# An image and text layer: first-stage loads reordered and split by columns, and the experts' chances chain moved within a block

### Which function is being tuned?

```python
x5 = concatenate([x, right, left, down, up], axis=-1)       # 16 images 224x224x3, 5 shifted copies
tokens = patchify(x5, 16)                                   # 196 tokens of 3840 features an image
ln = (tokens - mu) * rsqrt(var + 1e-3) * gamma + beta
h = concatenate([ln @ W + b, txt], axis=1)                  # W 3840x192; 128 text tokens follow
h = h + attention(layernorm(h))                             # 12 heads
probs = softmax(layernorm(h) @ router_w.T)                  # 8 experts
topk_probs, topk_idx = top_k(probs, 2)
running = 1 + 0.1 * (probs.sum(axis=0) - 1) + 0.01
balanced = topk_probs / running[topk_idx]; balanced /= balanced.sum(-1)
h = h + sum over both chosen experts of balanced * (silu(h_n @ w1.T) @ w2.T)
```

### What was edited?

The first batch's lines are cut at column 7 of 14 patches into an early part and a rest. SyncE loads the first four rows' early part, then its weight copies, then the other early parts, then the rest under a semaphore of its own; ScalarE issues its weight copies ahead of the neighbour lines. GpSimd, no longer VectorE, zeroes weight copies 2 to 4. The second batch is issued once the sums, the bias and all lines of the first have come. GpSimd's windows from column 7 on wait for the rest. In the experts' loop VectorE runs `goal` and `weigh` ahead of `x_half` and `finish`.

```diff
+        EARLY = GRID // 2
+        EARLY_LINE = (EARLY * PATCH + 1) * CH
-        def load_lines(q, bi, rows=range(0, PATCH, 4)):
+        def load_lines(q, bi, rows=range(0, PATCH, 4), part=slice(0, LINE), landed=None):
...
-                q.dma_start(lines[:, bi, 1 + r0:5 + r0, CH:CH + LINE], own[:, r0:r0 + 4, :]) \
-                    .then_inc(lines_in[bi], 16)
+                q.dma_start(lines[:, bi, 1 + r0:5 + r0, CH + part.start:CH + part.stop], own[:, r0:r0 + 4, part]) \
+                    .then_inc(lines_in[bi] if landed is None else landed, 16)
...
+        REST_LANDED = 16 * 4
+        def wait_clear(q, s):
+            if s < 2:
+                q.wait_ge(shift_clear, s + 2)
+            else:
+                q.wait_ge(more_clear, s - 1)
...
-            load_lines(sp, 0)
+            early, rest = slice(0, EARLY_LINE), slice(EARLY_LINE, LINE)
+            load_lines(sp, 0, [0], early)
             for s in range(0, SHIFTS, 2):
-                sp.wait_ge(shift_clear, s + 2)
+                wait_clear(sp, s)
                 load_shifted(sp, s)
+            load_lines(sp, 0, [4, 8, 12], early)
+            load_lines(sp, 0, range(0, PATCH, 4), rest, rest_in)
 
             sp.wait_ge(w_summed, SHIFTS)
             sp.wait_ge(bias_mm, 1)
+            sp.wait_ge(lines_in[0], LINES_LANDED)
+            sp.wait_ge(rest_in, REST_LANDED)
             load_lines(sp, 1)
...
+            for s in range(2, SHIFTS):
+                pool.memset(w_shift[:, s, :, :], 0.0).then_inc(more_clear, 1)
             pool.memset(lines[:, 0, 1:HALO - 1, 0:CH], 0.0).then_inc(consts, 1)
...
             clear(1)
-            with pool.Fori(1, GRID // SLOTS) as it:
+            for s in range(SLOTS, EARLY):
+                window(s, s % SLOTS, 0, s)
+            pool.wait_ge(rest_in, REST_LANDED)
+            for s in range(EARLY, EARLY + EARLY % SLOTS):
+                window(s, s % SLOTS, 0, s)
+            with pool.Fori((EARLY + EARLY % SLOTS) // SLOTS, GRID // SLOTS) as it:
...
+            for s in range(1, SHIFTS, 2):
+                wait_clear(act, s)
+                load_shifted(act, s)
             act.wait_ge(lines_clear, 1)
             act.wait_ge(shift_clear, 1)
             load_neighbours(act, 0)
-            for s in range(1, SHIFTS, 2):
-                act.wait_ge(shift_clear, s + 2)
-                load_shifted(act, s)
...
             dve.memset(spread[:, :, :, :, :, :], 0.0).then_inc(picked, 1)
-            for s in range(2, SHIFTS):
-                dve.memset(w_shift[:, s, :, :], 0.0).then_inc(shift_clear, 1)
...
             def middle(j, u):
                 h_half(j - 1, u - 1)
+                goal(j + 1, (u + 1) % AHEAD)
+                weigh(j + 1, (u + 1) % AHEAD)
                 x_half(j + 1, u + 1)
                 finish(j - 1, (u - 1) % AHEAD)
-                goal(j + 1, (u + 1) % AHEAD)
-                weigh(j + 1, (u + 1) % AHEAD)
```

More of the change, by code:

```diff
@@ L95, in tokenize @@
         shift_clear = sem("shift_clear")
+        more_clear = sem("more_clear")
         consts = sem("consts")
@@ L100, in tokenize @@
         lines_in = [sem(f"lines_in{i}") for i in range(BATCHES)]
+        rest_in = sem("rest_in")
         edges_in = sem("edges_in")
```

### What does the profiler show before the change?

The page is one execution under the profiler, slowest core; times in us unless marked ns, Lnnn a source line. Parts: engine busy times, 40 slices in busy tenths (PEclk is TensorE's granted clock), DMA queues, the critical chain, the costliest instruction groups (busy, mean ns, idle before and its releaser), DMA issues. The chain is left out here.

```text
span 1253.7 us, 27685 instructions
## 1 busy us (share of the span) xinstructions
PE 1016.7 (81%) x7372; PEld 843.1 (67%) x7373; DVE 795.2 (63%) x2600; ACT 602.2 (48%) x1249; POOL 372.3 (30%) x561
## 2 busy tenths in 40 slices
PE   1668884678999999999999999616888888888881
PEld 1668883457777777877777777515777777777770
DVE  4569997445677767777677776409555555555560
ACT  0057882135565555555565655405344444444440
POOL 2122211000023232333333333542233333333341
PEclk9988997578999999999999999957799999999996
DMA  8460002236444444444444443116233333333324
GB/s 195 80 174 24 19 19 69 48 83 178 100 101 105 111 120 104 113 108 117 108 118 102 108 99 100 57 33 177 34 53 52 52 52 51 52 51 51 51 29 140
DMA packets 107900, 107.92 MB, mean 86 GB/s; under 512 B 17280, under 2 KB 100628, under 8 KB 107760
## 3 DMA queue, kind: packets, MB, share of 16 engines
q1 hardware_dynamic: 87932, 85.31, 27.1%
q0 software_dynamic: 17664, 17.83, 9.3%
q10 hardware_dynamic: 2228, 3.93, 1.3%
HBM read 41.93 MB, written 28.90 MB: 56 GB/s over the span
## 5 line engine op out<-in xcount | busy, mean ns | idle before, releaser
L1191 DVE TENSOR_REDUCE row_max<-ps_s 128x2 f32<-128x648 f32 x248 | 201.3, 812 | 108.3 <-PE ps_s L1489 106.4
L1037 ACT ACTIVATE probs<-ps_t 108x512 f32<-108x512 f32 (+1 forms) x384 | 201.2, 575 | 58.9 <-PE ps_t L1515 52.3
L1888 POOL DMA_INDIRECT sum<-result,goal_int x88 | 137.0, 1557 | 241.5 <-DVE goal_int L2042 163.5
L1514 PE MATMUL ps_t<-q_lo,lat_one 128*108 128x324 f32 (+2 forms) x768 | 196.2, 293 | 2.7 <-DMA q_lo<-max_rows 1.9
L1515 PE MATMUL ps_t<-q_hi,lat_t 128*108 128x324 f32 (+2 forms) x768 | 187.7, 286 | 0.0
L1489 PE MATMUL ps_s<-lat_q,q_hi 128*128 128x324 f32 x481 | 134.1, 358 | 30.4 <-DMA q_hi<-q_couple 14.9
L2190 PE MATMUL ps_y<-w_both,hT_hi 128*128 x352 | 115.1, 382 | 38.1 <-DVE hT_lo L2046 38.1
L1514 PEld LDWEIGHTS ps_t<-q_lo,lat_one 128*108 128x108 f32 x768 | 134.5, 175 | 6.4 <-issue 3.9
L1515 PEld LDWEIGHTS ps_t<-q_hi,lat_t 128*108 128x108 f32 x768 | 134.7, 175 | 1.4
L954 POOL TENSOR_TENSOR h_back<-h_back,scaled 128x192 f32<-128x192 f32 x48 | 28.6, 597 | 359.0 <-DVE scaled L1208 235.9
L1489 PEld LDWEIGHTS ps_s<-lat_q,q_hi 128*128 128x128 f32 x481 | 78.3, 193 | 79.2 <-issue 32.6
(11 more groups left out here) (281 smaller groups left out, 2328.2 us busy)
## 6 DMA issues: line engine op xcount, KB each, us to landing
q_hi<-q_couple SPq DMA_DIRECT2D x384, 81.0 KB
lines<-in_x SPq DMA_DIRECT2D x8, 1176.0 KB
rows<-rows_by_expert SPq DMA_DIRECT2D x88, 100.5 KB, 2.3
q_lo<-q_lo SPq DMA_DIRECT2D x96, 81.0 KB
w_raw<-in_L_ffn_w SPq DMA_DIRECT2D x1, 3072.0 KB, 12.8
w_raw<-in_L_ffn_w SPq DMA_DIRECT2D x2, 1536.0 KB, 13.7
h<-tok SPq DMA_DIRECT2D x28, 84.0 KB
h_front<-h SPq DMA_DIRECT2D x16, 147.0 KB
```

Of the source, the lines that this page charges most:

```text
L1037: act.activation(probs[:, slot, a:b], ps_t[0:KEYS, a:b], ACT.Exp, scale=SCORE_SCALE).then_inc(probs_ready, 1)
L1191: dve.tensor_reduce(row_max[:, p, 2 * j:2 * j + chunks], src[:, :].rearrange("p (c m) -> p c m", c=2)[:, 0:chunks, 0:N], AX, ALU.max).then ...
L1514: pe.matmul(ps_t[0:KEYS, a:b], lat_one[:, p, keys], q_lo[:, p, queries], start=True, stop=False)
L1888: pool.indirect_dma_start(sum_dram[:, :], bass.IndirectOffsetOnAxis(goal_int[:, u, :], 0), result[:, u, :], None, compute_op=ALU.add).then ...
```

### How fast was the old version?

| what | value |
|---|---|
| median of three runs | 1251.4 us (1250.47 to 1255.82) |
| profiled execution | 1255.39 us, span 1253.7 us, mean granted clock 0.925 |
| busy share of the span | PE 81%, DVE 63%, ACT 48%, POOL 30% |
| 0 to 20 us | DMA share 0.85, 200 GB/s |
| 20 to 47 us | DMA share 0.81, 166 GB/s |
| 47 to 62 us | DMA share 0.02, 6 GB/s; DVE 14.38 busy |
| 62 to 110 us | DVE 33.01 of 48 us busy, DMA share 0.47 |
| 110 to 157 us | DVE 45.16 of 47 us busy, DMA share 0.07 |
| 950 to 1200 us (experts' loop) | PE 222.70 of 250 us busy, DVE 148.85, ACT 116.07 |
| ps_y, L2190, x352 | idle before it 38.1 us, ended by hT_lo of L2046 |
| x_lo, L2034, x88 | busy 37.0 us, idle before it 53.7 us, ended by x_hi of ScalarE |
| factors, L362 | starts at 19.06 us, 0.25 us |
| w_sum: L371 x9 and L373 x36 | busy 2.15 and 12.52 us |
| first bias products, L465 x18 | busy 6.07 us |

### What did the forecast say?

First stage bound by the second batch's landing, later steps by VectorE; an experts' block, after the change, by TensorE and the hT round trip alike. 1251.4 - 14 (first stage) - 31 (experts) = 1206 us, range 1193 to 1226.

### What happened to the run time?

Faster: a run takes 3.4% less time than it did.

The changed kernel took 1210.88 us (median of four, 1209.05 to 1214.15) beside 1253.61 us for the kernel before in the runs compared with it: 42.7 us less, a ratio of 0.9659 with a 95% interval of 0.9619 to 0.9700. The profiled execution took 1214.15 us, its span is 1212.4 us.

What follows compares the result with a forecast made beforehand.

Steps and rivals of the forecast that it cites:

- Experts, 31 us: Experts' loop: with the chain moved behind hT_lo, hT_lo no longer queues; about 0.36 us a block over 86 blocks, 31 us.
- x_lo: Experts' loop: comes some 0.3 us later, still in time; strongest way to slower if late, about 1294 us, slower 0.03.
- First stage, 14 us: First stage: second batch's load follows the first batch's rest at about 47 us instead of 61.4; 14 us off.
- The wrong step: First stage: the real limit is the second batch's landing, 29.2 us after its load's issue.
- sums and bias: First stage: with weights first, 14.7 and 20.2 us of work after the factors at about 19.3 us, ending at about 40.
- My 47 us for the landing of the first batch: First stage: the 8.5 MB of 0 to 47 us are the same bytes, so the second load can follow at about 47.
- The steps, which I had put 20 us earlier: First stage: the step pipeline, 20 us earlier, waits longer for its stores.

### Why was the prediction right, and where a step was not?

I had forecast 1206 us (1193 to 1226): 14 us from the first stage and 31 us from the experts, 45 us in all. It came to 1210.88 us, 42.7 us less than the kernel before.

- **Experts, 31 us: right in size and mechanism. This is the main cause of the gain.** VectorE took its instructions in the order of the program: before the change the low half hT_lo, which the second layer waits for, had its input ready at 1007.75 us in one traced block, but stood until 1008.18 us behind a chain of about 1 us that nobody needed so soon. Moved into the gap in which VectorE waited for x_hi, the chain costs nothing. The loop fell from 340.6 to 310.5 us, and TensorE's wait for hT_lo from 38.1 to 4.1 us. With this order alone in the kernel before, the time fell to 1226.15 us (ratio 0.9782), 28.5 us less than the kernel before beside it. With the weights put back behind and only the row numbers early, the wait came back at 33.0 us and the time to 1238.72 us. That x_lo, the low half of the first layer's input, would still come in time held: in one traced block after the change it ended 0.42 us before the first layer took it, and in 88 blocks the first layer waited for it once, 1.0 us, before as after. That it would come some 0.3 us later did not hold: in that block it starts 0.04 us after x_hi where it had started 0.03 us after it, as hT_lo, now earlier, leaves the chain 0.95 us until x_hi ends and not 0.6.
- **First stage, 14 us: right in size (14.2 us with each kernel taken against the kernel before beside it, 15.3 us by the plain medians), with one step wrong.** Right was that not the start of the steps but the stores of the tokens set the pace: with weights and steps early and only the second batch's load put back to its old moment, the stage lost all of its gain (attention at 205.99 us, 1230.16 us in all). Right was also that the load would go out at about 47 us; it did at 47.14. The cut of the lines by columns has no part in the gain that the runs could show: with whole lines the steps began 4.4 us later and the kernel took 1212.88 us.
- **The wrong step: that the landing of the second batch, for which the stage waits, is a matter of bytes and of when its load is issued.** With that load issued without waiting for the first batch's lines, all 16 DMA engines were full from 40 to 60 us and the time did not move (1212.15 us). What counts is the neighbour rows, the one line above and below each row of patches. While only the loads of 111 such rows were left, as much as 3 of 16 DMA engines were busy (share 0.19 to 0.20, 71 to 77 GB/s). That those three also carry their part of the lines, and so end last, is what fits all runs; single engines were not seen. In the kernel before all 16 stood nearly idle from 48 to 61 us (share 0.01), between the end of the first batch's loads and the end of sums and bias. There the sums waited for the weights until 38.26 us, 18.94 us behind the factors; with weights first they start at 16.30 us, right behind the factors. That closes most of the gap, and this is the gain of the first stage; what the zeroing by GpSimd adds to it no run separates. With the second batch's neighbour loads cut into 96 and 15 rows, the tail went and attention began at 182.31 instead of 188.00 us. My 47 us for the landing of the first batch, worked out from bytes, came out right by luck: most of its transfers were done by 41 us, and the tail at a share of 0.20 took until 46.5.
- The Trainium skill, "DMA: Bandwidth & Descriptors", section "Why a DMA increments its semaphore by 16 and not by 1", says that a copy runs on the largest number of engines, at most 16, that divides the slowest dimension of both its sides; by that rule 111 rows go on 3 engines and 96 on 16. The traces agree: a share of 0.19 with 111 rows, and no such tail with 96 and 15.
- **Mis-sized: sums and bias.** I had them end at about 40 us; they ended at 33.5. The 90 products took 17.14 us, 0.19 us each; I had added 20.2 us from rows in which the first 18 took 0.34 us each and the other 72 took 0.20. The factors came 3 us earlier as well, at 16.0 us. It changed nothing, since the lines came later. The steps, which I had put 20 us earlier, came 15 us earlier: VectorE began on the first at 44.28 instead of 59.68 us.
- **Not in the sum: attention.** Nothing in it was changed, but it lasted 612.2 us after and 606.7 before. In eight profiled executions it lasted 603.9 to 606.9 us in the three where it began at 204 to 206 us, and 608.7 to 612.2 us in the five where it began at 182 to 189 us. One of the three is the whole change with only the second batch's load put back (606.9 us), so the changed code alone did not lengthen it there. In the execution after, 4.5 of the 5.5 us lie ahead of the first `routed` rows, 132.5 us after attention's start and not 128.0; the other four early ones took 127.5 to 129.5 us there, so this part looks like scatter. By medians little loss shows: the first stage is worth 14.2 to 15.3 us, its start of attention 16.0 us earlier than with the experts' order alone (203.95 us). Whether an early start costs attention some us is open.

### What carries over to other kernels?

Put work that nobody waits for into the gap where its engine waits itself, behind the result that others want next: look for an instruction that starts late though its input is ready. Before counting bytes for a landing, look at the DMA share of the last stretch: here a tail at 3/16 was left by loads of 111 rows, and cutting them into 96 and 15 removed it. To find which of several early things matters, put one back to its old moment and leave the others.

### What did the runs show of the hardware that was not expected?

- A load of 111 partitions leaves a tail at a DMA share of 0.19 to 0.20 and 71 to 77 GB/s, while full stretches run at a share of 1.03 to 1.05 and 255 to 280 GB/s. Issuing the second batch's lines earlier, without waiting for the first batch's, did not end the tail earlier; it was 12 to 13 us long instead of 8.
- After the change TensorE stood idle from 33.5 to 47 us, and its granted clock was 0.50 (1.2 GHz) from 38 to 65 us and 1.00 (2.4 GHz) from 66 us. The kernel before has the same, shorter: idle from 65.2 to 71.3 us, 0.50 from 69 to 78 us. At the lower clock the first steps' matmuls took 0.39 us each, before as after, and 0.26 at the higher. The longer stretch cost nothing here, as the third token then waited 7.24 us for the stores.
